# Attention with scores in 64-row tiles, values in 32-column tiles, and row sums taken from the Exp instructions

**Profile.** How to read it: one execution, slowest core, us unless ns; L and a number is a source line. 1 busy time by engine, 2 the same in 40 slices (tenths; PEclk the granted TensorE clock), 3 DMA queues, 4 the chain that set the end, 5 groups by cost and what they waited for, 6 DMA issues and landing times.

```text
span 297.4 us, 5649 instructions
## 1 busy us (share of the span) xinstructions
PE 271.2 (91%) x1634; PEld 239.6 (81%) x1634; DVE 249.3 (84%) x713; ACT 164.9 (55%) x534; POOL 132.3 (44%) x161
## 2 busy tenths in 40 slices
PE   3499996899999999999999999999999999859876
PEld 2349995899999898898989898988897998648654
DVE  1767759899999698787878787879999998999991
ACT  1145367689686547575757575655665664332321
POOL 0564527543438332354545444456444437433710
PEclk9999999899999999999999999999999999999979
DMA  4991000000000000000000000000000000000001
GB/s 100 320 367 48 1 1 0 2 0 2 2 1 2 18 2 18 3 19 0 18 0 18 0 18 0 18 0 20 1 20 1 18 2 19 0 18 2 18 18 35
DMA packets 9051, 8.54 MB, mean 29 GB/s; under 512 B 1580, under 2 KB 8775, under 8 KB 9031
## 3 DMA queue, kind: packets, MB, share of 16 engines
q1 hardware_dynamic: 7255, 7.50, 8.0%
q10 hardware_dynamic: 1776, 0.79, 1.0%
HBM read 6.19 MB, written 2.10 MB: 28 GB/s over the span
## 4 chain that ended last, share of the span: by engine, by line
PE 46%; DVE 16%; issue 16%; POOL 15%; DMA 2%; ACT 2%; SPq 0%; POOLq 0%; DVEq 0%; ACTq 0%
PE psO L1694 8%; PE psT L1700 8%; PE psO L1686 8%; POOL ha L1473 5%; POOL hq L1476 5%; PE psO L1717 4%; DVE ha L880 3%; PE psG L1609 3%; DMA X<-in_x 2%; PE psS L1652 2%; PE psG L1673 2%; PE psG L1677 2%; PE psG L1672 2%; PE psS L1655 2%; PE psS L1658 2%
## 5 line engine op out<-in xcount | busy, mean ns | idle before, releaser
L413 ACT ACTIVATE probs<-psS,negmax 128x77 f32<-128x77 f32 x256 | 60.5, 341 | 11.2 <-DVE negmax L836 11.2
L1694 PE MATMUL psO<-wdT,hT 128*128 128x256 f32 x192 | 46.5, 393 | 2.9 <-DVE X L884 2.2
L1694 PEld LDWEIGHTS psO<-wdT,hT 128*128 128x128 f32 x192 | 36.1, 196 | 9.7 <-DVE X L884 2.8
L1672 PE MATMUL psG<-wgh,xqh 128*128 128x512 f32 (+1 forms) x96 | 38.7, 404 | 4.2 <-DVE h L853 2.9
L1686 PE MATMUL psO<-vblk,pT 128*128 128x51 f32 x320 | 38.9, 274 | 0.5 <-DVE X L884 0.5
L1686 PEld LDWEIGHTS psO<-vblk,pT 128*128 128x128 f32 x320 | 38.4, 195 | 0.9 <-DVE X L884 0.9
L1473 POOL TENSOR_TENSOR ha<-hc,ha 128x704 f32<-128x704 bf16 x15 | 23.7, 1582 | 33.5 <-DVE ha L880 33.5
L1673 PE MATMUL psG<-wgl,xqh 128*128 128x512 f32 (+1 forms) x96 | 35.9, 374 | 0.0
L836 DVE TENSOR_REDUCE negmax<-psS 128x4 f32<-128x308 f32 x64 | 28.6, 469 | 6.8 <-PE psS L1658 6.5
L440 ACT ACTIVATE pT<-psT 128x512 f32<-128x512 f32 (+1 forms) x48 | 24.5, 526 | 16.7 <-PE psT L1700 16.3
L486 ACT ACTIVATE th<-psG 128x256 f32<-128x256 f32 (+1 forms) x48 | 17.5, 370 | 28.3 <-PE psG L1677 28.1
(11 more groups left out here) (117 smaller groups left out, 631.4 us busy)
## 6 DMA issues: line engine op xcount, KB each, us to landing
out_x<-X SPq DMA_DIRECT2D x16, 128.0 KB, 1.7
X<-in_x SPq DMA_DIRECT2D x2, 512.0 KB, 9.4
wraw<-in_L_ffn_w_down SPq DMA_DIRECT2D x1, 704.0 KB, 9.6
wraw<-in_L_ffn_w_gate ACTq DMA_DIRECT2D x1, 640.0 KB, 10.1
wraw<-in_L_ffn_w_up SPq DMA_DIRECT2D x1, 640.0 KB, 9.0
X<-in_x SPq DMA_DIRECT2D x4, 128.0 KB, 7.2
X<-in_x SPq DMA_DIRECT2D x2, 256.0 KB, 8.6
vblk<-in_vmask SPq DMA_DIRECT2D x2, 255.0 KB, 7.2
```

The costliest lines, as they stand in the source:

```text
L413: ins = act.activation(probs[:, p, hd * S:(hd + 1) * S], psS[g % 2][:, k * S:(k + 1) * S], ACT.Exp, bias=negmax[:, p, hd:hd + 1])
L1672: pe.matmul(o, xqh[:, p, k], wgh[:, k, at:at + w], start=(k == 0), stop=False)
L1694: return pe.matmul(psO[1][:, 0:D], hT[:, p, c * P:(c + 1) * P], wdT[:, c, :], start=(c == first), stop=(c == last))
```

**Timings so far.**

| what | before |
|---|---|
| time, median of 3 runs (lowest to highest) | 293.65 us (293.38 to 294.12) |
| span of the profiled execution (its own time is not listed apart) | 297.4 us |
| busy: PE, DVE, ACT, POOL | 271.2, 249.3, 164.9, 132.3 us |
| one loop iteration, 155.84 to 170.90 us | 15.06 us |
| PE, DVE, ACT, POOL busy in it | 14.93, 12.71, 9.40, 7.16 us |
| granted PE clock in it | 1.00 |
| ACT copies of a transposed 128x256 tile out of PSUM (L445, L450), mean in 140 to 200 us | 0.38 us |

**Task.**

```python
q = (layernorm(x) @ Wq + bq)           # heads: 16 x 16
k, v = ctx @ Wk + bk, ctx @ Wv + bv    # 77 rows
weights = softmax(q k^T * 16 ** -0.5)  # 77 keys for each head
x = x + tanh(g_xattn) * ((weights @ v) @ Wo + bo)
y = layernorm(x)
# fp4: quantize and dequantize in blocks of 16 along the last dimension
h = silu(fp4(y) @ fp4(Wg).T) * (fp4(y) @ fp4(Wu).T)      # 704 wide
x = x + tanh(g_ffn) * (fp4(h) @ fp4(Wd).T)
```

**Change tried.** Scores: the calls for four heads each become calls for eight heads. Each product of 128 rows by 308 columns is now two kinds of matmul, one in the upper and one in the lower 64 rows of the array, each with its own PSUM bank.

Values: the masked values become the stationary operand, 32 columns (two heads) at a time, and the transposed probabilities move, 128 columns. Per tile 10 products become 17, and the result comes out transposed. Row sums come from the `accum_out` of the Exp instructions; their reciprocals are spread to 256 columns by POOL, transposed by PE, copied out by ACT and multiplied in by DVE. The transposition of the attention result is gone.

```diff
             def exps(n, p, g):                                            # ACT
-                ins = act.activation(probs[...], psS[...], ACT.Exp, bias=negmax[...])
+                ins = act.activation(probs[...], psS[...], ACT.Exp, bias=negmax[...], accum_out=rsum[:, p, hd:hd + 1])
...
-            def att_out(n, p):
-                done(act, b_atT, 1, n)
-                done(act, b_wo, 1, n - 2)
-                act.activation(attT[:, p], psT[1][:, 0:KC * P], ACT.Copy).then_inc(b_atTs, 1)
+            def sum_out(n, p):
+                done(act, b_rcT, 1, n)
+                done(act, b_at, 1, n - 2)
+                act.activation(rinvT[:, p], psT[1][:, 0:KC * P], ACT.Copy).then_inc(b_rcTs, 1)
...
             def iteration(i, par):                                        # ACT
                 probs_out(i - 1, pb, 2)
                 exps(i, ps, 0)
                 q_rounded(i + 1, pq)
+                sum_out(i - 1, pb)
                 h_magic(i - 3 - LAG, pd)
                 x_hi(i - 2 - LAG, pc)
                 exps(i, ps, 1)
                 tanh(i - 2 - LAG, pc, 0)
-                att_out(i - 1, pb)
                 exps(i, ps, 2)
...
+            def sum_inv(n, p):                                            # DVE
+                done(dve, s_ex, NG, n)
+                done(dve, b_rcE, 1, n - 2)
+                dve.reciprocal(rinv[:, p], rsum[:, p]).then_inc(b_rc, 1)
+
             def att_norm(n, p):
                 done(dve, b_pv, 1, n)
-                dve.reciprocal(rsum[:, p], o[:, :, HD]).then_inc(b_rc, 1)
-                done(dve, b_rc, 1, n)
-                done(dve, b_atT, 1, n - 2)
-                dve.tensor_tensor(att[:, p]..., o[:, :, 0:HD], rsum[:, p].unsqueeze(2).to_broadcast([P, NH, HD]), ALU.mult).then_inc(b_at, 1)
+                done(dve, b_rcTs, 1, n)
+                done(dve, b_wo, 1, n - 2)
+                dve.tensor_tensor(attT[:, p], psO[1][:, 0:KC * P], rinvT[:, p], ALU.mult).then_inc(b_at, 1)
...
                 maxima(i, ps, 0)
                 maxima(i, ps, 1)
+                sum_inv(i - 1, pb)
                 x_add(i - 2 - LAG)
                 norm_q_stats(i + 2, ps)
...
+            def sum_each(n, p):                                           # POOL
+                done(pool, b_rc, 1, n)
+                done(pool, b_rcT, 1, n - 2)
+                pool.tensor_tensor(rinvE[:, p].rearrange("p (h d) -> p h d", d=HD),
+                                   rinv[:, p].unsqueeze(2).to_broadcast([P, NH, HD]),
+                                   one[:, :].unsqueeze(2).to_broadcast([P, NH, HD]), ALU.mult).then_inc(b_rcE, 1)
...
             def iteration(i, par):                                        # POOL
                 add_bias(i + 1)
                 rstd(q_mv, q_ve, q_rstd, q_xn, mv1, ve1, rstd1, i + 2, ps)
+                sum_each(i - 1, pb)
                 h_quant(i - 3 - LAG, pd)
...
-            def scores(n, p, g):                                          # PE
-                o, hi, lo = psS[g % 2][:, 0:GW], kh[:, p, k, at:at + GW], kl[:, p, k, at:at + GW]
-                pe.matmul(o, qh[:, p, k], hi, start=True, stop=False)
-                pe.matmul(o, ql[:, p, k], hi, start=False, stop=False)
-                pe.matmul(o, qh[:, p, k], lo, start=False, stop=True).then_inc(s_sc, 1)
+            def scores(n, p, k):
+                if k == 0:
+                    done(pe, s_ex, NG, n - 1)
+                else:
+                    done(pe, s_ex, NG, n, 2)
+                halves = [(psS[r][:, 0:GW], slice(r * P // 2, (r + 1) * P // 2), slice(r * GW, (r + 1) * GW)) for r in range(2)]
+                for o, rows, cols in halves:
+                    pe.matmul(o, qh[rows, p, k], kh[rows, p, k, cols], start=True, stop=False)
+                for o, rows, cols in halves:
+                    pe.matmul(o, ql[rows, p, k], kh[rows, p, k, cols], start=False, stop=False)
+                for o, rows, cols in halves:
+                    pe.matmul(o, qh[rows, p, k], kl[rows, p, k, cols], start=False, stop=True).then_inc(s_sc, 1)
...
             def values(n, p, c0, c1):
                 for c in range(c0, c1):
-                    at = head_base(c) * VW
-                    ins = pe.matmul(psO[1][:, at:at + SLOTS * VW], pT[:, p, c * P:(c + 1) * P], vblk[:, p, c, :], ...)
+                    for t in head_pairs(c):
+                        j, at = t % 4, (2 * t - head_base(c)) * HD
+                        ins = pe.matmul(psO[1][j * PAIRW:(j + 1) * PAIRW, t // 4 * P:(t // 4 + 1) * P],
+                                        vblk[:, p, c, at:at + PAIRW], pT[:, p, c * P:(c + 1) * P], ...)
...
-            def att_T(n, p):
-                turn(psT[1], att[:, p], KC).then_inc(b_atT, 1)
+            def sums_T(n, p):
+                done(pe, b_rcE, 1, n)
+                free(pe, (b_pTs, 3, n, 3))
+                turn(psT[1], rinvE[:, p], KC).then_inc(b_rcT, 1)
...
             def iteration(i, par):                                        # PE
                 xn_T(i + 1, pq)
                 probs_T(i - 1, pb, 1)
                 scores(i, ps, 0)
-                scores(i, ps, 1)
                 probs_T(i - 1, pb, 2)
                 q_proj(i + 1, pq)
                 values_a(i - 1, pb)
+                values_b(i - 1, pb)
+                sums_T(i - 1, pb)
                 x_T(i - 2 - LAG, pc)
-                values_b(i - 1, pb)
-                scores(i, ps, 2)
                 gate_up(i - 2 - LAG, pc, 0)
-                att_T(i - 1, pb)
+                scores(i, ps, 1)
                 gate_up(i - 2 - LAG, pc, 1)
                 attention_out(i - 1, pb)
-                scores(i, ps, 3)
                 probs_T(i, ps, 0)
```

More of the change, by code:

```diff
@@ L58 @@
 SC = (NH * S + P - 1) // P
-SLOTS = 3
-VW = HD + 1
+SLOTS = 4
+SHIFTS = 3
+ROWS_A = 8
+PAIRW = 2 * HD
 JW = 256
@@ L74, in head_base, with head_pairs @@
 def head_base(c):
-    return min(c * P // S, NH - SLOTS)
+    return min(c * P // S // 2 * 2, NH - SLOTS)
+def head_pairs(c):
+    return range(c * P // S // 2, min((c + 1) * P, NH * S) // S // 2 + 1) if c < SC - 1 else range(NH // 2 - 1, NH // 2)
 def constants():
@@ L82, in constants @@
     kmask = (row[:, None] // HD == np.arange(HPC)[None, :]).astype(np.float32)
-    vmask = np.zeros((P, SC, SLOTS, VW), np.float32)
+    vmask = np.zeros((P, SC, SLOTS, HD), np.float32)
     for c in range(SC):
@@ L102, in build @@
         kmask = sb("kmask", [P, HPC])
-        vblk = sb("vblk", [P, B, SC, SLOTS * VW])
+        vblk = sb("vblk", [P, B, SC, SLOTS * HD])
         wq = sb("wq", [P, KC, D])
@@ L118, in build @@
         below1 = sb("below1", [P, 1])
+        one = sb("one", [P, 1])
         scratch = sb("scratch", [P, 6])
@@ L121, in build @@
         ctxT = sb("ctxT", [P, KC, B, S])
-        rows = sb("rows", [S, SLOTS * S])
+        rows = sb("rows", [S, SHIFTS * S])
         vs = sb("vs", [S, B, D])
@@ L156, in build @@
         rsum = sb("rsum", [P, 2, NH])
-        att = sb("att", [P, 2, D])
+        rinv = sb("rinv", [P, 2, NH])
+        rinvE = sb("rinvE", [P, 2, D])
+        rinvT = sb("rinvT", [P, 2, KC * P])
         attT = sb("attT", [P, 2, KC * P])
@@ L212, in build @@
         s_sc, s_mx, s_ex, s_px = sem("s_sc"), sem("s_mx"), sem("s_ex"), sem("s_px")
-        (b_pT, b_pTs, b_pv, b_rc, b_at, b_atT, b_atTs, b_wo, b_x1, b_st, b_mv, b_ve, b_rstd, b_xn, b_max,
+        (b_pT, b_pTs, b_pv, b_rc, b_rcE, b_at, b_rcT, b_rcTs, b_wo, b_x1, b_st, b_mv, b_ve, b_rstd, b_xn, b_max,
          b_scale, b_inv, b_a, b_c, b_t, b_r, b_q) = [
-            sem(n) for n in ("b_pT", "b_pTs", "b_pv", "b_rc", "b_at", "b_atT", "b_atTs", "b_wo", "b_x1",
+            sem(n) for n in ("b_pT", "b_pTs", "b_pv", "b_rc", "b_rcE", "b_at", "b_rcT", "b_rcTs", "b_wo", "b_x1",
                              "b_st", "b_mv", "b_ve", "b_rstd", "b_xn", "b_max", "b_scale", "b_inv", "b_a", "b_c",
@@ L410, in exps @@
                     done(act, b_pT, 3, n - 2)
+                    done(act, b_rc, 1, n - 2)
                 for k in range(GH):
@@ L413, in exps @@
                     ins = act.activation(probs[:, p, hd * S:(hd + 1) * S], psS[g % 2][:, k * S:(k + 1) * S],
-                                         ACT.Exp, bias=negmax[:, p, hd:hd + 1])
+                                         ACT.Exp, bias=negmax[:, p, hd:hd + 1], accum_out=rsum[:, p, hd:hd + 1])
                     if hd == 8 * P // S:
@@ L509, in head @@
                 weights_c(2)
+                sum_out(0, 0)
                 q_rounded(2, 0)
@@ L512, in head @@
                 exps(1, 1, 1)
-                att_out(0, 0)
                 weights_hi(0)
@@ L524, in head @@
                 exps(2, 0, 0)
+                sum_out(1, 1)
                 exps(2, 0, 1)
@@ L538, in head @@
                 exps(3, 1, 0)
+                sum_out(2, 0)
                 exps(3, 1, 1)
@@ L549, in head @@
                 x_magic(0)
+                sum_out(3, 1)
                 exps(4, 0, 0)
@@ L568, in head @@
                 exps(5, 1, 0)
```

(131 more changed lines are left out.)

33 lines of the change are left out of this document (7 added, 26 removed).

**Outcome.** The changed kernel takes 351.54 us (median of four runs, 348.55 to 355.39) against 293.88 us; the prediction's range ended at 318 us.

The account below looks back on a forecast made before the run. PE was taken to bound the loop; six iterations at +1.6 us give +10 us, head and tail perhaps +3, so 293.65 + 13, about 306.5 us. Predicted 306 us, range 292 to 318; slower by over 0.3% 0.73.

Parts of the forecast that it names:

- head and tail at "perhaps +3": Tiles outside the six loop iterations, with other orders and idle PE: perhaps +3 us in all.
- The loop's mechanism: Row-sum path delays the loop's gate product from 161.43 to about 163.4; iteration about 16.7 us, +1.6; six give +10 us.
- The values: Value product on PE, per tile: about 2.2 us becomes 3.7 one after another, about 3 if neighbouring column tiles overlap.
- The scores: Score matmuls on PE, twelve to a tile, 0.14 us apart: 0.85 us goes if the row halves overlap fully.
- way to the other side: Values under 1.2 us, scores half, sums early: PE saves 1.2 us per loop tile, near 280 us; faster 0.22.
- third condition: In the way to the other side: sums arrive early enough for ACT, as the iteration's phases shift.
- PE bounds the kernel: Loop: PE busy 14.93 of 15.06 us, so the change is worth PE's work and what PE waits for.
- The accumulating Exps: Exps with accumulated sums add ACT time on top; no size given.

**Why the prediction was wrong.**

The direction was right and the size was not: 306 us were forecast, in a range to 318, and about 350 were measured.

**The main cause.** The new path of the row sums (reciprocals on DVE, spreading on POOL, transposition on PE, copy on ACT) stands in front of other work on engines that keep their order, and everything behind it waits. With this path alone left out, the kernel took 299.75 us: 50.1 of the 55.9 us lost were back. Inside the loop it is nearly all the order of the path that costs, not its work: with the path's four steps moved within the loop alone, all of them still done, an iteration fell from 17.0 to 20.0 us to 15.4, and the kernel to 338.62 us. That it is the order in head and tail too was not shown by a run.

**The step that failed: head and tail at "perhaps +3".** The prediction worked the loop out from rows, +10 us, and put a guess for the other ten tiles. By the start of DVE's last residual sum of tiles 1, 7 and 15, the head lost 26 us, the loop 17 and the tail 11: 37 us stood where 3 were put. The path makes longer waits in the head than in the loop. Up to tile 1 PE waited 7.2 us for the spread reciprocals, in three waits, and DVE 9.1 us, in four, for the last Exp in front of its reciprocals; POOL's order there has whole weight steps in front of the spreading. How the 26 us divide among such waits is not shown. One case from the timeline of the changed kernel, DVE, POOL and then PE:

```profile
51.45 0.25 DVE L953 RECIPROCAL rinv<-rsum 128x16 f32<-128x16 f32 x1 [1.14 <-ACT probs L424]
...
57.41 1.38 POOL L1489 TENSOR_TENSOR wa<-wraw,wr 128x704 f32<-128x704 f32 x1 [2.47 <-DVE wr L804]
...
59.54 0.61 POOL L1517 TENSOR_TENSOR rinvE<-rinv,one 128x256 f32<-128x256 f32 x1
...
55.05 1.34 PE L1736 MATMUL psO<-pT,vblk 128*32 128x128 f32 x34
60.21 0.44 PE L1752 MATMUL psT<-ident,rinvE 128*128 128x128 f32 x2 [3.82 <-POOL rinvE L1517]
```

The reciprocals were there at 51.70 us. POOL stood in a weight step that itself waited for DVE, spread them at 59.54, and PE was idle for 3.82 us. With the path left out, the marker for tile 1 fell from 137.4 back to 110.5 us (before: 111.1); with the accumulating Exps alone left out it fell to 128.0, so 9 of the 26 us hang on these. How much of the head's and the tail's loss another order would win back was not measured.

**The loop's mechanism: right, and nearly its size.** The prediction had the row sums' path delay the first gate product. It let that product start 7.56 us into the iteration (163.4 less 155.84); it started 7.36 us in (181.04 less 173.68). It gave 16.7 us for an iteration, though its own terms (7.56 up to that product, and 9.5 behind it less 0.2 for transposes that go) add up to nearly 16.9; with the accumulating Exps alone left out, iterations took 16.9 us, and with them the four undisturbed ones took 17.0 to 17.3. What it left out is the clock: in two iterations, of 18.7 and 20.0 us, PE's idle time was followed by the 1.2 GHz level, and gate products started 0.43 us apart instead of 0.23; in three others as long an idle time left it at full speed. That makes 17.9 us on average.

**The values: mis-sized.** The prediction priced 34 value instructions at 3 to 3.7 us, from 0.11 us for one with 128 moving columns, and saw only neighbours overlap. They took 1.34 us, against about 2.2 us for the 20 of before. In the trace most start in groups of four, 13 to 14 ns apart, a group about every 0.11 us: the 32-column tiles run side by side almost throughout, and the block was 2.8 times as fast as one after another (34 times 0.11 over 1.34). The Trainium skill has it so: "TensorEngine Tiling (Array Packing)", section Tiling Modes, lets different tiles work in parallel, and its section Overview gives up to 4 times for four; the trace agrees on the first and shows 2.8 for the block. The scores fell nearly as forecast: two matmuls start in the 0.14 us of one, though a block of six took 0.62 us (174.43 to 175.05) where half of the 0.93 before would be 0.47. The prediction's way to the other side, near 280 us, so had its values and scores nearly right; its third condition, sums that come early enough for ACT, did not hold.

**"PE bounds the kernel", so the change is worth what it does to PE's work: not borne out.** With the tilings alone (no row sums, no accumulation) PE was busy for about 13.9 us of an iteration instead of 14.93, but the iteration stayed at 14.8 us (before: 15.06, in a profiled execution about 1% longer than the timed runs), and the kernel took 291.4 us, 1.5% less than before. PE then waited 0.9 us for DVE and ACT in front of the gate product, so its shorter work mostly turned into waits. Before, PE had work while ACT copied the quantized rows, as the timeline of the kernel before shows:

```profile
160.05 0.44 PE L1700 MATMUL psT<-ident,xq 128*128 128x128 f32 x2
160.33 0.77 PE L1686 MATMUL psO<-vblk,pT 128*128 128x51 f32 x6
160.92 0.39 PE L1652 MATMUL psS<-kh,qh 128*128 128x308 f32 x1
161.14 0.30 PE L1655 MATMUL psS<-kh,ql 128*128 128x308 f32 x1
161.28 0.31 PE L1658 MATMUL psS<-kl,qh 128*128 128x308 f32 x1
161.43 0.39 PE L1672 MATMUL psG<-wgh,xqh 128*128 128x512 f32 x1
```

The change put these values ahead of the transposition and the scores behind the gate product. Whether the new tilings would gain more with other work left in that place was not tried.

**The accumulating Exps: named, not priced.** Each is followed by an instruction of its own, 256 in all. Leaving the accumulation out alone saved 14.5 us (335.3 us), and 8.3 us where the path was gone (291.4 against 299.75).

**The scores for eight heads: no cause.** With the old score matmuls put back into the changed kernel it took 348.99 us; with the new ones alone in the kernel before, 298.16 us, 1.2% more than before.

**What to carry to other kernels.**

When a change adds a chain across several engines, price the place of each of its calls in each engine's order, and do it for the unrolled head and tail as well as for the loop: there the same chain met waits of nearly 4 us against 1.4. An engine's high busy share does not say that less work on it shortens the period as much; ask what ends the wait behind the work that you take away. And a result that an instruction gives on the side can be an instruction of its own: look for it in the rows before counting it as free.

**What the runs showed of the hardware.**

The accumulator output of an Exp instruction is a second instruction on ACT. From the page of the changed kernel:

```profile
L424 ACT ACTIVATE probs<-psS,negmax 128x77 f32<-128x77 f32 x256 | 79.6, 337 | 13.3 <-DVE negmax L848 12.8
...
L424 ACT ACTIVATION_READ_ACCUMULATOR probs<-psS,negmax 128x1 f32 x256 | 55.9, 218 | 0.0
```

A read lasts 218 ns, but overlaps the next Exp: Exps start 0.30 us apart with it and about 0.21 without (four in 0.83 us before, 158.03 to 158.86). From the timelines of ACT, changed and then before:

```profile
176.13 0.32 ACT L424 ACTIVATE probs<-psS,negmax 128x77 f32<-128x77 f32 x1
176.34 0.20 ACT L424 ACTIVATION_READ_ACCUMULATOR probs<-psS,negmax 128x1 f32 x1
176.43 0.33 ACT L424 ACTIVATE probs<-psS,negmax 128x77 f32<-128x77 f32 x1
...
158.03 0.97 ACT L413 ACTIVATE probs<-psS,negmax 128x77 f32<-128x77 f32 x4
158.86 0.65 ACT L430 ACTIVATE qh<-psO,bqc 128x128 fp32r<-128x128 f32 x2
```

Column tiles of 32 with fp32 operands ran 34 instructions in 1.34 us, and pairs of 64-row tiles started in 0.14 us. The mean granted clock was 0.937 over the changed kernel and 0.989 with the path left out; where it had fallen to 1.2 GHz behind PE's waits, in two of the loop's six iterations, gate products started 0.43 us apart instead of 0.23. There the waits were followed by a loss beyond their own length.
